# Second expert layer: the comparisons of the width tree stand together ahead of the thirteen bodies

**Trace summary.** One profiled execution on the slowest core, in us unless ns is written; L12 is line 12 of the kernel. 1 busy time (PEld: TensorE's weight loads), 2 busy tenths in 40 slices (PEclk: granted clock), 3 DMA queues, 4 the chain that ended last, 5 costly groups with the idle time before them and its releaser, 6 DMA issues. The chain is left out here.

```text
span 2125.7 us, 22511 instructions
## 1 busy us (share of the span) xinstructions
PE 1691.5 (80%) x7620; PEld 1179.6 (55%) x7621; DVE 734.4 (35%) x1583; ACT 491.7 (23%) x1077; POOL 242.5 (11%) x277
## 2 busy tenths in 40 slices
PE   0786778777959998499994999899729787979692
PEld 0683556662325543367772444455427677978682
DVE  7915999928550044100002554234320000000003
ACT  1233444410002200022220333345301111112210
POOL 0002443402010000100001000122030000000003
PEclk9756888768979999599996999779859899989896
DMA  6003132110040200499954000100244424455403
GB/s 212 4 10 119 62 103 92 42 48 0 0 156 22 79 0 0 159 361 312 302 196 145 25 15 7 28 0 0 85 159 172 169 98 153 158 192 191 176 34 109
DMA packets 87685, 223.13 MB, mean 105 GB/s; under 512 B 11267, under 2 KB 24980, under 8 KB 77813
## 3 DMA queue, kind: packets, MB, share of 16 engines
q1 hardware_dynamic: 80366, 202.69, 27.5%
q0 software_dynamic: 7168, 18.45, 2.8%
HBM read 197.35 MB, written 23.76 MB: 104 GB/s over the span
## 5 line engine op out<-in xcount | busy, mean ns | idle before, releaser
L1699 PE MATMUL pair_ph<-g_XT,slot_W 128*128 128x240 f32 (+6 forms) x1024 | 197.3, 358 | 70.9 <-issue 70.8
L1699 PEld LDWEIGHTS pair_ph<-g_XT,slot_W 128*128 128x128 f32 x1024 | 183.7, 202 | 84.1 <-issue 73.5
L1708 PE MATMUL pair_py<-g_NY,slot_W 128*128 128x240 f32 (+6 forms) x1024 | 182.1, 340 | 4.3 <-ACT g_NY L1654 3.2
L1708 PEld LDWEIGHTS pair_py<-g_NY,slot_W 128*128 128x128 f32 x1024 | 171.5, 190 | 14.9 <-ACT g_NY L1654 5.2
L1618 DVE TENSOR_SCALAR g_NY<-pair_py,pair_b2e 128x240 f32<-128x240 f32 (+6 forms) x32 | 13.9, 435 | 433.7 <-PE pair_py L1708 433.7
L1452 PEld LDWEIGHTS ffn_ph<-g_XT,slot_W 128*128 128x128 f32 x1024 | 118.0, 195 | 4.2 <-issue 4.2
L1452 PE MATMUL ffn_ph<-g_XT,slot_W 128*128 128x125 f32 x1024 | 118.2, 278 | 0.4 <-ACT g_XT L1406 0.4
L1471 PE MATMUL ffn_py<-slot_W,g_XT 128*125 128x512 f32 x256 | 111.7, 594 | 0.6 <-issue 0.5
L1075 PE MATMUL mlp_py<-slot_W,mlp_HT 128*100 128x512 f32 x256 | 111.1, 592 | 0.7 <-ACT mlp_HT L1039 0.7
L1654 ACT ACTIVATE g_NY<-pair_ph,pair_b1e 128x240 f32<-128x240 f32 (+6 forms) x128 | 55.5, 434 | 174.3 <-PE pair_ph L1699 174.3
L1383 DVE TENSOR_TENSOR ffn_Y<-ffn_py,ffn_b2r 125x512 f32<-125x512 f32 x8 | 5.5, 692 | 249.4 <-PE ffn_py L1471 163.1
(11 more groups left out here) (352 smaller groups left out, 2591.3 us busy)
## 6 DMA issues: line engine op xcount, KB each, us to landing
slot_W<-in_e_w_dram SPq DMA_DIRECT2D x32, 4096.0 KB, 23.6
topk_CT<-in_ctxT_dram SPq DMA_DIRECT2D x8, 1083.0 KB, 9.5
slot_W<-in_W_dram SPq DMA_DIRECT2D x2, 4096.0 KB, 22.5
topk_CR<-in_ctx_dram SPq DMA_DIRECT2D x8, 960.0 KB
rows<-kern_zeros SPq DMA_DIRECT2D x6, 1024.0 KB
pair_XE<-rows SPq DMA_DIRECT2D x8, 768.0 KB, 4.5
results<-pair_Y POOLq DMA_DIRECT2D x8, 768.0 KB, 4.1
topk_Wf<-in_Wf_dram SPq DMA_DIRECT2D x8, 512.0 KB, 3.5
```

What stands on the lines that cost most here:

```text
L1699: ins = pe.matmul(ph[:, f % 4, 0:w], W1[:, k, f * 128:(f + 1) * 128], XET[:, k, 0:w], start=k == 0, stop=k == KD - 1)
L1708: ins = pe.matmul(py[:, m % 2, 0:w], W2[:, f, m * 128:(m + 1) * 128], HT[:, f, 0:w], start=f == 0, stop=f == KF - 1)
```

**Starting point.**

| what | value |
|---|---|
| time, median of 3 runs | 2127.6 us (2125.37 to 2131.02) |
| the profiled execution: its time, its span | 2127.48 us, 2125.7 us |
| granted TensorE clock, mean | 0.862 of full speed |
| TensorE matmul busy | 1691.5 us (80%) |
| VectorE, ScalarE, GpSimd busy | 734.4 us (35%), 491.7 us (23%), 242.5 us (11%) |
| DMA queue that moves instructions for TensorE's size of page (q8) | 93 packets, 1.52 MB |
| second expert layer, first to last matmul of L1699 and L1708 | 1597.5 to 2085.3 us |

**Task.**

```python
xe = xe.at[idx1, pos1].add(xt * keep1[:, None])
xe = xe.at[idx2, pos2].add(xt * keep2[:, None])
h = jax.nn.gelu(jnp.einsum('ecd,edf->ecf', xe, W1) + b1[:, None, :], approximate=False)
ye = jnp.einsum('ecf,efd->ecd', h, W2) + b2[:, None, :]
out = ye[idx1, pos1] * (w1 * keep1)[:, None] + ye[idx2, pos2] * (w2 * keep2)[:, None]
```

**Patch.** Before, a comparison, the whole code of its lower half, and the whole code of its upper half stand behind one another, at every level of the tree: to reach an upper half the engine jumps over the bodies of the lower one, and at the end of a lower half it jumps over the upper one. After, the twelve comparisons stand together, each body stands behind them, a chosen leaf of the tree is one branch to its body, and a body ends with one branch to the code that follows the last body. The work in the bodies is the same. The semaphores of the final gather are made once and shared by both expert layers, so that the second layer's count starts at 16.

```diff
-        s_g = [c.sem(f"gathered{b}") for b in range(B)]
+        s_g = G.gathered
...
-def by_level(eng, level, lo, hi, counters, body):
-
-    if hi - lo == 1:
+def by_level(nc, eng, name, level, counters, body):
...
+    only = [eng.engine]
+    leaf = lambda i: f"{name}_width{i}"
+
+    part = lambda lo, hi: f"{name}_levels{lo}_{hi}"
+
+    def choose(lo, hi):
+        if hi - lo == 1:
+            eng.br(leaf(lo))
+            return
+        mid = (lo + hi) // 2
+        eng.br_lt(level, mid, on_true=part(lo, mid), on_false=part(mid, hi))
+        for l, h in ((lo, mid), (mid, hi)):
+            with nc.body(part(l, h), valid_engines=only):
+                choose(l, h)
+
+    choose(0, len(WIDTHS))
+    for i, w in enumerate(WIDTHS):
         for s, at in counters:
             s.next = at
-        body(WIDTHS[lo])
-        return
-    mid = (lo + hi) // 2
-    with eng.If(level < mid):
-        by_level(eng, level, lo, mid, counters, body)
-    with eng.Else():
-        by_level(eng, level, mid, hi, counters, body)
+        with nc.body(leaf(i), valid_engines=only):
+            body(w)
+            eng.br(f"{name}_done")
+    nc.switch_bb(f"{name}_done")
...
-                by_level(dve, level_of(dve, e), 0, len(WIDTHS), [(V, V.next)], rows)
+                by_level(nc, dve, "pair_rows", level_of(dve, e), [(V, V.next)], rows)
...
-                dve.wait_ge(s_g[b], 32)
+                dve.wait_ge(s_g[b], 16 + 32)
...
-                by_level(act, level_of(act, e), 0, len(WIDTHS), [(A, A.next)], hidden)
+                by_level(nc, act, f"pair_hidden{next(calls)}", level_of(act, e), [(A, A.next)], hidden)
...
-                by_level(pe, level_of(pe, e), 0, len(WIDTHS), [(P, P.next)], products)
+                by_level(nc, pe, f"pair_products{next(calls)}", level_of(pe, e), [(P, P.next)], products)
...
+        G.gathered = [c.sem(f"gathered{b}") for b in range(B)]
```

More of the change, by code:

```diff
@@ L1564, in row_bank @@
             return py[:, n, :] if n < 2 else ph[:, n, :]
+        calls = iter(range(99))
         def level_of(eng, e):
```

**Forecast.** TensorE was taken to set the end in the second expert layer; its idle time ahead of first products would fall from 70.8 to 37.5 us, 33.3 us less, giving 2095 us, between 2083 and 2109 us.

**After the run.** Change in run time: -1.4%.

After the change the kernel takes 2098.97 us (median; 2095.80 to 2103.83) where the kernel before takes 2129.31 us in the same comparison: a ratio of 0.9861 (95% interval 0.9837 to 0.9886), 30.3 us less. In the profiled executions the span fell from 2125.7 to 2095.3 us, by 30.4 us.

What follows compares the result with a forecast made beforehand.

Steps and rivals of the forecast that it cites:

- code fetched after jumps: Ahead of each expert's first product on TensorE: 70.8 us idle in all, read as code fetched after jumps over bodies.
- One far jump: Entry to a body on TensorE after the change: 3.99 us as for expert 5, 6.76 us for experts 2 and 4.
- the sum: TensorE's eight entries after the change: 6 x 3.99 + 2 x 6.76 = 37.5 us against 70.8 us, 33.3 us less.
- Comparisons: In the choice of a body: same number as before, put side by side; no cost of their own in the sum.
- Products behind a gap: TensorE's products just after an idle gap: slow before and would stay so; no change counted.
- The way out of a body: TensorE leaving a body: nothing taken for it, as the queue of products already covers it.
- ScalarE's and VectorE's trees: Choice of body on these two engines: nothing taken, since they run while TensorE works or waits.
- The way to a slower kernel: Each TensorE branch costs expert 1's 11.74 us: eight make 93.9 us, 23 us more, time 2151 us; slower: chance 0.03.

**Why the prediction was right.**

The main cause: TensorE, which sets the end in the second expert layer, jumped over bodies one, two or three times on its way to the body of an expert's width, and stood still after each chain of jumps. With the comparisons side by side it jumps to the body once. That took its idle time ahead of the first products from 70.9 to 38.8 us, and the kernel from 2129.3 to 2099.0 us. Three runs show it from three sides. The change on TensorE alone gives the whole gain (2099.6 us, 0.9842 of before, 0.9814 to 0.9871), and the change on ScalarE and VectorE alone none (1.0004 of before, 0.9979 to 1.0028). Exchanging the halves of the nested tree, with the same comparisons, moved the idle time to other experts as the jumps moved: 16.40 to 5.16 us where three jumps became one, 1.45 to 11.38 us where one short jump became three. And one more far jump on each way of the new kernel put the idle time up to 79.3 us and the time to 2138.95 us. These last two kernels were timed once each; their part in the argument is the idle time of each expert, which moved by up to 11 us, where two kernels with the same program for TensorE differ by at most 1.6 us.

Point by point, with the prediction of 2095 us (2083 to 2109 us) beside the measured 2098.97 us:

- The idle time was read as code fetched after jumps, from the way that it goes with the path through the tree. That it goes with the jumps was right. That fetching fills it is supported and not shown: in the kernel before, seven of the eight idle stretches have one to four instruction packets of 16 KB moving in them (expert 5's 3.99 us has one), but with one more far jump on each way five of the eight stretches, 7.9 to 11.6 us long, have none that the trace recorded. The Trainium skill, page "Runtime: NRT & Kernel Launch", section "Instruction fetch mechanics", says that instructions are fetched ahead in sequence only, and that a taken branch out of the fetched window stalls the engine until the target's page has come. The trace agrees as far as the stall goes (3.99 us ahead of expert 5 behind one far jump).
- One far jump was priced at expert 5's 3.99 us, and at 6.76 us where the loop comes round: 37.5 us for the eight entries. They took 37.4 us, and two stops inside bodies, which the sum didn't have, 1.5 us more. (The 70.8 us that the sum started from hold such a stop as well, of 0.7 us.) That the sum came out so close is partly luck: single terms were off both ways, with expert 0's entry at 2.13 us, expert 1's at 5.11 us and expert 7's at 3.38 us.
- Comparisons were taken to cost nothing beside one another. Asked one after the other, eight where the tree asks four, they left the entries of experts 1 and 3 unchanged (4.94 and 4.71 us, against 5.11 and 4.81 us). Two other experts stopped longer inside their bodies in that kernel (3.70 and 2.75 us); its time was 0.24% above the changed kernel's, and the intervals of the two against the kernel before overlap.
- Products behind a gap were taken to be as slow as before. That term was left out and is 3.7 us: 201.0 us busy against 197.3 us, all of it in experts 6 and 7 (24.60 to 26.77 us and 15.92 to 17.59 us), whose granted clock fell from 0.92 to 0.84 and from 1.00 to 0.90. The gap's length alone doesn't explain it: ahead of expert 7 it grew from 1.45 to 3.38 us, but ahead of expert 6 it shrank from 16.40 to 4.84 us.
- The way out of a body was taken to cost nothing. The turning between experts 6 and 7, right behind the way out of expert 6's body, took 4.58 us where it took 7.74 us, of which 1.31 us was one stop that was released by nothing but TensorE's own issue. That gave 3.2 us back and happens to cancel most of the 3.7 us; which jump the slow turning belonged to wasn't tried.
- ScalarE's and VectorE's trees were taken to be hidden. They are, as the change on these two alone shows (1.0004 of before). ScalarE comes next: with TensorE's choice taken out altogether, 7.8 of the 9.6 us of idle time that remain ahead of the first products are waits for ScalarE.
- The way to a slower kernel was one branch that costs what expert 1's entry cost, 11.74 us, in all eight entries. It didn't come about, since that figure belongs to two jumps in a row; with a second far jump added to the new kernel, four of the eight entries did come to 11.5 to 11.6 us.

What stays open: what exactly fills the idle stretch behind a jump; why three jumps cost 16.40 us before and 11.38 us with the tree's halves exchanged, as much as two jumps there; why expert 0's two jumps cost only 5.44 and 8.21 us in these two trees; and why a loop's way back and a far jump together cost 6.6 to 7.0 us where two far jumps cost 11.5 us.

**What to carry to other kernels.**

Where an engine chooses among long pieces of straight code, read "idle, released by issue" ahead of each piece and set it beside the jumps on the way there: here the far jumps in a row were paid, and the comparisons were not to be seen. Put the comparisons together so that one far jump is left, do it first on the engine that sets the end, and look for what then ends last. How much the remaining choice costs can be measured by writing the pieces out for one input: without comparisons, jumps and loop on TensorE the kernel took 2043.8 us, another 55 us less, and what TensorE then waited for was mostly ScalarE. That kernel serves one set of inputs alone.

**What the runs showed of the hardware.**

- The idle time behind far jumps doesn't go with the number of instruction packets. The queue q8 moves TensorE's instructions: its packets changed with TensorE's tree alone (81) and not with ScalarE's and VectorE's (93, as before). It brought 93 packets (1.52 MB, 16.3 KB each) before, 81 after, 75 with one more far jump and 46 with TensorE's eight experts written out without a choice; the kernel with 75 stood idle twice as long as the one with 81 (79.3 and 38.8 us). That one fetch waits behind another would fit this, but isn't shown: of the 75 packets only three move in the eight idle stretches.
- Gaps can be paid twice on TensorE: with the choice taken out, and so without the gaps of the entries, the same 1024 products took 190.3 us instead of 201.0 us, at a granted clock of 0.98 instead of 0.94 over 417 us of the layer. It isn't in proportion: the kernel before stood idle for 70.9 us, and its products took 197.3 us.
- A stop can follow the entry: an engine that has just jumped can stop again after 2 to 11 products, released by nothing but its own issue (0.6 to 3.7 us in the kernel after and in the one that asks its comparisons one after the other).
